# A two-layer decoder on eight cores: discarded matmuls in TensorE's pauses, and one projection moved ahead of a norm

## The chip, the cores and the metric

The kernel runs on the 8 cores of one Trainium2 chip. Every core takes 4 of the 32 sequences (256 tokens) and all the weights, and no core talks to another. The metric is the device time of the slowest core in microseconds. Three runs of the kernel before took 321.01, 315.19 and 315.56 us; the median is 315.56 us.

Engines are named as in the profile: PE is TensorE, DVE VectorE, ACT ScalarE, POOL GpSimd, SP the engine that issues all DMAs.

## The reference, cut to what matters

```
x = layernorm(x + L0_attn(x))          # linear attention, 16 heads       ("lin")
x = layernorm(x + L0_xattn(x, ctx))    # cross attention with rope        ("cross")
x = layernorm(x + L0_ffn(x))           # self attention ("self0"), then 8 experts, top 2 ("moe")
x = layernorm(x + L1_attn(x))          # grouped attention, 32 heads      ("self1", named grouped)
x = layernorm(x + L1_xattn(x, ctx))    # latent cross attention           ("query", then "latent")
x = layernorm(x + L1_ffn(x))           # ternary weights, silu            ("ffn")
```

Each line needs the whole of the one above for the same token, so the sublayers stand in a chain. Softmax, the norms and the choice of experts are done in float32.

## The kernel before, in words

A core's 256 tokens are two tiles of 128 tokens, which the code calls pairs (each is two sequences of 64). `X` holds the tokens by row, `XT` the same transposed, as PE wants its inputs. A sublayer handles pair 0 and pair 1 in a software pipeline: `pipelined` walks over the units, and each stage has a lag that says how many units behind the first it comes. The order in which the stages stand in an engine's list is the order in which that engine executes them, and an engine never overtakes a wait. Engines are tied by semaphores alone (`wait_done`: the producer has finished unit u; `wait_freed`: the consumer has released the buffer). There is no planner; all of the order is written by hand. `ps` is PSUM, 8 banks of 512 float32 per partition.

Between two sublayers the work is a chain over several engines: PE projects the heads (L904), DVE adds the residual (L216), takes the moments (L221, L225, L227), POOL raises to the power of minus one half (L236), DVE normalizes (L242, L248), PE transposes (L293), ACT copies to SBUF (L305), and PE projects for the next sublayer (L755). In these chains PE has pauses of some microseconds.

`keep_warm(bank, n)` (L726) issues n bf16 matmuls of 128x512 whose result nobody reads, into a PSUM bank that is free at that moment. The kernel before has such calls already in the attention sublayers (ahead of the transposes of the probabilities and of the values) and in the last sublayer (L729 in the profile).

What the change and the prediction touch:
- the start of cross attention: `rotate_q` on DVE (L1099 to L1105) rotates and weighs the queries of a pair; PE transposes them (L744), ACT copies them (L950), PE makes the scores with a mask matmul first (L794, L809), DVE takes the maximum (L1052) and subtracts it (L1059), ACT takes the exponential (L982). Ahead of the exponential of the first pair, ACT's list has `ternary_sum_act(0)` (L1775), which waits for the DMA of the last sublayer's weights, and a piece of splitting expert 0's weights (L1471).
- the end of cross attention: PE transposes pair 0 and pair 1 (L293, lag 3 behind `turn`), and only then comes self attention's `project` for pair 0 (L755), 16 matmuls per pair. DVE's list has, between cross and self attention, `rotate_kv_dve` (L1643 to L1649) and two pieces of `split_low` for expert 0 (L1476), and after them `spread_k` (L1117), which self attention's scores need. ACT's list has `ternary_sum_act(1)` there, ahead of the copy of pair 0's queries.
- the end of the experts: DVE accumulates (L1459), takes the moments and normalizes (L1506 to L1514), POOL raises to the power (L1520), PE transposes (L1529), `latent_keys_pe` transposes keys (L706), ACT copies (L1536), and grouped attention projects (L755) and starts folding the latent weights (L1578 on PE, L1614 on ACT, L1628 on DVE).
- the end of grouped attention: PE turns the heads of the last unit (L880), ACT copies them (L1015) after the folding work that stands ahead (L1610), PE projects (L904), the norm chain follows, PE transposes pair 0 and pair 1 (L293) into bank 6, one after the other. The second waits until DVE has read the first out of the bank (`dve_low_x`, L312). Then `query_pe` multiplies (L1673), DVE rotates (L1720) and subtracts (L1708).

## Time and profile before

| what | value |
|---|---|
| median of three runs | 315.56 us |
| the profiled execution's own time | 313.59 us |
| its span, slowest core (core 2) | 311.8 us |
| spans of the 8 cores | 308.9 to 311.8 us |
| PE busy | 246.4 us (79%) |
| DVE, ACT, POOL busy | 196.0, 131.1, 106.2 us |

The span runs from the first to the last instruction of a core; the rest of the execution's time lies outside it. Times in the profile count from the start of the span.
### The profile page before, as it was taken

To read this page: it belongs to the slowest core of one execution; us is meant where nothing else is said; L and a number is where in the kernel's file an instruction comes from. 1 tells how busy PE (TensorE), PEld (TensorE's weight loads), DVE (VectorE), ACT (ScalarE), POOL (GpSimd) and SP (SyncE) were. 2 spreads that over 40 slices of the span, in tenths; PEclk is the share of its full clock that TensorE was granted. 3 is DMA by queue.
4 is the path that set the end of the run, shared out by engine and by line. 5 is a ranking of instruction groups with operands and counts; after the bars stand their busy time and mean duration, and the time that the engine had idled before them with its cause. 6 is when DMAs were issued, how large, how long until landed. Compare 5 with 4: busy or idle time off the path is not lost.

```text
span 311.8 us, 4992 instructions; the slowest of 8 cores (308.9 to 311.8 us)
## 1 busy us (share of the span) xinstructions
PE 246.4 (79%) x1940; PEld 205.3 (66%) x1948; DVE 196.0 (63%) x383; ACT 131.1 (42%) x271; POOL 106.2 (34%) x108
## 2 busy tenths in 40 slices
PE   0566399598597899889995999899589995969883
PEld 0333146566487798888894767568389995937652
DVE  0068664784348997789884267886438871385753
ACT  0241064445374567844650338645232332134340
POOL 1070100400657856444630403007538771001100
PEclk9979779899879999999999799999659997999998
DMA  7999600000005653466944940000000000000000
GB/s 198 308 341 318 219 4 0 2 1 2 0 17 187 202 169 95 146 202 211 301 166 121 325 160 3 2 0 2 0 0 2 0 2 1 2 0 3 0 0 34
DMA packets 4007, 29.20 MB, mean 94 GB/s; under 512 B 656, under 2 KB 1424, under 8 KB 2192
## 3 DMA queue, kind: packets, MB, share of 16 engines
q1 hardware_dynamic: 3984, 28.89, 28.7%
q8 instruction: 15, 0.25, 0.3%
q14 instruction: 8, 0.07, 0.1%
HBM read 28.62 MB, written 0.26 MB: 93 GB/s over the span
## 4 chain that ended last, share of the span: by engine, by line
PE 43%; DVE 27%; issue 9%; ACT 8%; DMA 7%; POOL 4%; SPq 1%; POOLq 0%; DVEq 0%; ACTq 0%
PE ps L1368 6%; DVE big_r L1442 5%; PE ps L1673 4%; PE ps L904 4%; DMA small<-in_small 4%; PE ps L1688 3%; DMA big<-in_experts 3%; PE ps L755 3%; PE ps L865 2%; PE ps L1578 2%; DVE work L1720 2%; PE ps L1584 2%; PE ps L1383 2%; DVE mid_r L1476 2%; DVE work L1059 2%
## 5 line engine op out<-in xcount | busy, mean ns | idle before, releaser
L1368 PE MATMUL ps<-big_r,mid_r 128*128 128x256 f32 x384 | 51.5, 295 | 8.8 <-DVE mid_r L1476 7.1
L1368 PEld LDWEIGHTS ps<-big_r,mid_r 128*128 128x128 f32 x384 | 49.3, 201 | 10.8 <-DVE mid_r L1476 8.6
L236 POOL TENSOR_TENSOR stat<-stat,tables 128x2 f32<-128x2 f32 (+1 forms) x10 | 6.7, 675 | 101.1 <-DVE stat L229 66.3
L1476 POOL TENSOR_TENSOR mid_r<-big,mid_r 128x1024 fp32r<-128x1024 f32 x15 | 36.8, 2468 | 10.4 <-ACT mid_r L1471 10.4
L1442 DVE TENSOR_TENSOR big_r<-work,big_r 128x256 fp32r<-128x256 f32 x32 | 39.3, 1234 | 0.9 <-ACT big_r L1420 0.3
L1471 ACT ACTIVATE mid_r<-big 128x1024 fp32r<-128x1024 f32 x24 | 25.2, 1052 | 1.3 <-DMA big<-in_experts 1.3
L1383 PE MATMUL ps<-mid_r,big_r 128*128 128x256 f32 x192 | 24.2, 283 | 0.0
L1383 PEld LDWEIGHTS ps<-mid_r,big_r 128*128 128x128 f32 x192 | 23.6, 192 | 0.0
L1439 DVE TENSOR_TENSOR work<-work,ps 128x256 f32<-128x256 f32 x32 | 13.3, 417 | 13.2 <-ACT work L1415 9.7
L1420 ACT ACTIVATE big_r<-work 128x256 fp32r<-128x256 f32 x32 | 13.3, 415 | 19.2 <-DVE work L1439 19.0
L1720 DVE TENSOR_TENSOR work<-ps,tables 128x512 f32<-128x512 f32 x24 | 15.5, 686 | 8.1 <-PE ps L1673 7.4
L1052 DVE TENSOR_REDUCE scores_max<-ps 128x16 f32<-128x1024 f32 x10 | 12.2, 1221 | 12.8 <-PE ps L804 8.5
L1673 PE MATMUL ps<-x_high,mid_r 128*128 128x256 f32 x96 | 17.8, 308 | 1.1 <-DVE XT_r L312 1.1
L1673 PEld LDWEIGHTS ps<-x_high,mid_r 128*128 128x128 f32 x96 | 15.3, 217 | 1.5 <-issue 1.5
L982 ACT ACTIVATE work<-work 128x1024 f32<-128x1024 f32 x10 | 10.6, 1056 | 13.5 <-DVE work L1059 13.5
L1628 DVE TENSOR_TENSOR mid_r<-ps,mid_r 128x384 fp32r<-128x384 f32 x16 | 8.7, 556 | 11.9 <-ACT mid_r L1614 11.8
L1415 ACT ACTIVATE work<-ps 128x256 f32<-128x256 f32 x32 | 12.1, 379 | 9.5 <-PE ps L1368 8.9
L1736 POOL TENSOR_TENSOR work<-work 128x256 f32<-128x256 f32 x12 | 12.6, 1052 | 9.2 <-DVE work L1720 9.2
L729 PE MATMUL ps<-causal,ident_bf 128*128 128x512 bf16 x58 | 15.2, 380 | 0.5 <-issue 0.2
L1578 PE MATMUL ps<-big 128*128 128x192 f32 x64 | 14.2, 361 | 1.7 <-DVE mid_r L1628 1.7
L1578 PEld LDWEIGHTS ps<-big 128*128 128x128 f32 x64 | 11.1, 205 | 4.3 <-DVE mid_r L1628 4.2
L382 PE MATMUL ps<-XT,big 128*128 128x128 f32 x16 | 4.0, 429 | 11.4 <-DMA tables<-in_tables 11.4
(234 smaller groups left out, 498.2 us busy)
## 6 DMA issues: line engine op xcount, KB each, us to landing
big<-in_experts SPq DMA_DIRECT2D x8, 1536.0 KB, 7.9
big<-in_latent SPq DMA_DIRECT2D x2, 2048.0 KB, 15.4
big<-in_latent SPq DMA_DIRECT2D x1, 2560.0 KB, 10.9
big<-in_ffn SPq DMA_DIRECT2D x1, 2048.0 KB, 20.6
big<-in_early SPq DMA_DIRECT2D x1, 1544.0 KB, 16.0
big<-in_latent SPq DMA_DIRECT2D x1, 1536.0 KB, 9.9
small<-in_small SPq DMA_DIRECT2D x1, 964.5 KB, 12.2
big<-in_early SPq DMA_DIRECT2D x1, 768.0 KB, 6.1
```

Of the source, the lines that this page charges most:

```text
L729: nc.tensor.matmul(ps[:, bank, :], ident_bf[:, :], causal[:, :], start=True, stop=True)
L1368: mm = pe.matmul(ps[:, 2 * n + m % 2, 0:GT], w[:, kc * I + m * P:kc * I + (m + 1) * P], x_parts[:, b, kc, c * GT:(c + 1) * GT], start=y + ...
L1383: mm = pe.matmul(ps[:, 4 + t, 0:D], hidden[:, us, a, m, t * P:(t + 1) * P], expert[slot][b].down[:, m * D:(m + 1) * D], start=m + y == 0, ...
L1420: act.activation(hidden[:, us, 0, m - 1], h_full[:, (m - 1) % 2], ACT.Copy).then_inc(moe.h_high.sem, 1)
L1439: dve.tensor_tensor(h_full[:, m % 2], silu[:, m % 2], ps[:, 2 + m % 2, 0:GT], ALU.mult).then_inc(moe.h.sem, 1)
L1442: dve.tensor_tensor(hidden[:, us, 1, m - 1], h_full[:, (m - 1) % 2], hidden[:, us, 0, m - 1].bitcast(F32), ALU.subtract).then_inc(moe.h_lo ...
L1471: nc.scalar.activation(piece_of(w_parts[e % 2][:, 0], n), piece_of(raw[e % 2], n), ACT.Copy).then_inc(moe.w_high.sem, 1)
L1476: eng.tensor_tensor(piece_of(w_parts[e % 2][:, 1], n), piece_of(raw[e % 2], n), piece_of(w_parts[e % 2][:, 0], n).bitcast(F32), ALU.subtra ...
L1578: mm = pe.matmul(bank[:, kc * QC:(kc + 1) * QC], lw.wq[:, at0 * D + kc * P:at0 * D + (kc + 1) * P], lw.wkcq[:, at0 * QC:(at0 + 1) * QC], s ...
L1673: mm = pe.matmul(ps[:, 2 * t + x, 0:GT], fold_q[:, a, kc, at0:at0 + P], (x_high, XT_r)[b][:, kc, bass.ds(i * GT, GT)], start=y + kc == 0, ...
L1720: ins = dve.tensor_tensor(turned[:, t, 2 * n:2 * n + 2].rearrange("p x (b s) -> p x b s", s=S), halves_in, table, ALU.mult)
L1736: pool.tensor_tensor(turned[:, b, 0], turned[:, b, 0], turned[:, b, 1], ALU.subtract)
```

## The change: what it does

1. `keep_warm` calls are added on PE: 18 matmuls before the transposed queries of cross attention's pair 0 and 2 before pair 1's; 3 before cross attention's transposes of pair 0; 2 before those of pair 1; 12 before the transposes behind the experts and 2 before grouped attention's first projection; 6 before grouped attention's output projection of pair 1; 11 before the transposes of pair 1; 4 before the first query product.
2. Cross attention's transposes of pair 1 move behind self attention's projection of pair 0. The ACT copy of them moves into self attention, behind the copy of pair 0's queries. `ternary_sum_act(1)` moves behind the copy of pair 1's queries.
3. `rotate_kv_dve` moves behind self attention's `spread_k` of pair 0 on DVE. The two pieces of `split_low` for expert 0 move from DVE to POOL, at the start of self attention, and wait there for `rotate_kv_dve`.
4. Grouped attention's transposes of pair 0 and 1 go to banks 0 and 1 in place of bank 6, one lag earlier, and wait for the last unit's scores to be read in place of the other pair's `dve_low_x`.

```diff
-        XT_BANK = {"cross": 2, "self1": 6}
+        def xt_bank(L, p):
+            return {"cross": 2, "self1": p}.get(L.kind, 5)
...
             if L.kind == "self1":
-                wait_freed(nc.tensor, fold.x_low, unit, 1)
+                wait_done(nc.tensor, L.s.subbed, 2 * PAIRS - 1)
...
-            turn_x = turn + 3
+            turn_x = turn + (2 if kind == "self1" else 3)
...
                 if L.kind == "cross":
+                    keep_warm(5, 2 if p else 18)
                     wait_done(pe, s.xq, p)
...
                 if L.kind == "self0":
+                    if p == PAIRS - 1:
+                        keep_warm(2, 2)
+                        pe_transpose_x(cross, p, slot)
                     wait_done(pe, cross.s.xe, p)
...
                 else:
+                    if L.kind == "self1" and p == PAIRS - 1:
+                        keep_warm(3, 6)
                     wait_done(pe, s.avT, u)
...
+                if L.kind == "cross":
+                    if p == PAIRS - 1:
+                        return
+                    keep_warm(3, 3)
+                if L.kind == "self1" and p == PAIRS - 1:
+                    keep_warm(3, 11)
                 if a == L.upp - 1:
                     pe_transpose_x(L, p, slot)
...
+            def copy_last_xt(i, k):
+                if k == 0:
+                    act_copy_xt(cross, PAIRS - 1, PAIRS - 1)
...
             stages += [(exponent, g.scores)]
+            stages += [(copy_av, g.turn)] if L.kind == "latent" else [(copy_qkv, g.project)] if L.kind != "self1" else []
             if L.kind == "self0":
-                stages += [(lambda i, k: k or ternary_sum_act(1), g.project)]
-            stages += [(copy_av, g.turn)] if L.kind == "latent" else [(copy_qkv, g.project)] if L.kind != "self1" else []
+                stages += [(copy_last_xt, g.project), (lambda i, k: k and ternary_sum_act(1), g.project)]
...
                 ins.then_inc(s.kbd.sem, 1)
+                if p == 0:
+                    dve.wait_ge(cross.s.vbd.sem, PAIRS)
+                    rotate_kv_dve()
...
+            if L.kind == "self0":
+                pool.wait_ge(fold.kv.sem, 4)
+                for n in range(2):
+                    split_low(pool, moe.w_low, 0, n)
...
         def norm_pe():
+            keep_warm(1, 12)
...
                 if k == 0:
+                    keep_warm(5, 4)
                     pe.wait_ge(fold.act.sem, H1)
...
             latent_keys_pe()
+            keep_warm(1, 2)
             pe.wait_ge(norm.xe.sem, norm.xe.base + PAIRS // 2)
...
             soft_dve(cross)
-            dve.wait_ge(cross.s.vbd.sem, PAIRS)
-            rotate_kv_dve()
-            for n in range(2):
-                split_low(dve, moe.w_low, 0, n)
             soft_dve(causal_self)
```

## Rows read from the trace of the kernel before

**Rows 1.** Span and mean granted clock by core: core 7.
```profile
core 7: 310.1 us, clock 0.936
```

**Rows 2.** The page's granted clock in 40 slices of the span, in tenths.
```profile
PEclk9979779899879999999999799999659997999998
```

**Rows 3.** Window of core 2: length, PE, PEld, DVE, ACT, POOL busy (instructions), clock, DMA share, GB/s.
```profile
38.00:42.00 4.00, 3.59 (x21) 1.57 (x22) 0.34 (x2) 2.35 (x5) 0.00 (x0) 0.50 0.04 12
```

**Rows 4.** Chain of waits, core 2 (start, us, what): a matmul form at either clock.
```profile
171.54 2.35 PE ps L755 x12
185.49 1.53 PE ps L755 x12
173.89 1.29 PE ps L1578 x4
176.41 0.93 PE ps L1578 x4
227.49 7.26 PE ps L1673 x36
242.40 4.27 PE ps L1673 x36
294.05 1.73 PE ps L729 x8
```

**Rows 5.** Timeline around cross attention's start, core 2 (idle before and its releaser in brackets).
```profile
36.96 0.66 PE L744 MATMUL ps<-tables,work 128*128 128x128 f32 x2 [4.68 <-DVE work L1105]
40.08 1.91 ACT L1775 ACTIVATE up_q<-big 128x2048 bf16<-128x2048 f32 x1 [0.80 <-DMA big<-in_ffn]
41.98 1.04 ACT L1471 ACTIVATE mid_r<-big 128x1024 fp32r<-128x1024 f32 x1
44.26 1.06 ACT L982 ACTIVATE work<-work 128x1024 f32<-128x1024 f32 x1 [1.23 <-DVE work L1059]
```

**Rows 6.** The same on core 7, ACT.
```profile
43.76 1.04 ACT L982 ACTIVATE work<-work 128x1024 f32<-128x1024 f32 x1
```

**Rows 7.** Timeline from cross to self attention, core 2.
```profile
56.26 0.63 ACT L305 ACTIVATE XT<-ps,small 128x128 f32<-128x128 f32 x2 [1.65 <-PE ps L293]
58.19 0.41 DVE L248 TENSOR_SCALAR work<-work,stat 128x256 f32<-128x256 f32 x1 [0.80 <-POOL stat L236]
65.87 1.23 DVE L1052 TENSOR_REDUCE scores_max<-ps 128x16 f32<-128x1024 f32 x1 [0.25 <-PE ps L809]
```

**Rows 8.** Timeline behind the experts, core 2: first and last step of the chain.
```profile
166.99 0.48 DVE L1459 SCALAR_TENSOR_TENSOR X<-ps,cwe,X 128x256 f32<-128x256 f32 x1 [0.90 <-PE ps L1383]
170.12 0.67 PE L1529 MATMUL ps<-tables,X 128*128 128x128 f32 x4 [3.17 <-DVE X L1514]
```

**Rows 9.** Timeline from grouped attention to the query products, core 2.
```profile
220.71 2.07 PE L904 MATMUL ps<-l1a_w,work 128*128 128x256 f32 x4 [1.35 <-ACT work L1015]
224.85 0.41 DVE L242 TENSOR_SCALAR X<-work,stat 128x256 f32<-128x256 f32 x1 [0.67 <-POOL stat L236]
225.74 0.66 PE L293 MATMUL ps<-tables,X 128*128 128x128 f32 x2 [2.53 <-DVE XT_r L312]
236.77 1.29 DVE L1720 TENSOR_TENSOR work<-ps,tables 128x512 f32<-128x512 f32 x2
```

**Rows 10.** The same on core 7.
```profile
220.29 1.13 PE L904 MATMUL ps<-l1a_w,work 128*128 128x256 f32 x4 [1.35 <-ACT work L1015]
234.15 1.29 DVE L1720 TENSOR_TENSOR work<-ps,tables 128x512 f32<-128x512 f32 x2
```

**Rows 11.** DVE on core 2: one form beside POOL's L1476, and alone.
```profile
159.08 1.97 DVE L1442 TENSOR_TENSOR big_r<-work,big_r 128x256 fp32r<-128x256 f32 x1
161.49 0.42 DVE L1442 TENSOR_TENSOR big_r<-work,big_r 128x256 fp32r<-128x256 f32 x1
```

**Rows 12.** POOL on core 2: page group of the split; timeline, first use behind a pause.
```profile
L1476 POOL TENSOR_TENSOR mid_r<-big,mid_r 128x1024 fp32r<-128x1024 f32 x15 | 36.8, 2468 | 10.4 <-ACT mid_r L1471 10.4
77.45 0.72 POOL L254 TENSOR_TENSOR X<-X,work 128x256 f32<-128x256 f32 x1 [15.25 <-DVE work L216]
```

More of the change, by code:

```diff
@@ L289, in pe_transpose_x @@
             if L.kind == "self1":
-                wait_freed(nc.tensor, fold.x_low, unit, 1)
+                wait_done(nc.tensor, L.s.subbed, 2 * PAIRS - 1)
             src = xo[:, slot] if L.rms else X[:, unit, :]
             for kc in range(KC):
-                mm = nc.tensor.transpose(ps[:, XT_BANK.get(L.kind, 5), kc * P:(kc + 1) * P], src[:, kc * P:(kc + 1) * P], T.ident)
+                mm = nc.tensor.transpose(ps[:, xt_bank(L, unit), kc * P:(kc + 1) * P], src[:, kc * P:(kc + 1) * P], T.ident)
             mm.then_inc(L.s.xtr.sem, 1)
@@ L304, in act_copy_xt @@
                 dst = xe[:, slot, kc, :] if L.router else x_high[:, kc, unit * P:(unit + 1) * P] if L.kind == "self1" else XT[:, kc, bass.ds(unit * P, P)]
-                a = nc.scalar.activation(dst, ps[:, XT_BANK.get(L.kind, 5), kc * P:(kc + 1) * P], ACT.Copy, scale=scale)
+                a = nc.scalar.activation(dst, ps[:, xt_bank(L, unit), kc * P:(kc + 1) * P], ACT.Copy, scale=scale)
             a.then_inc(L.s.xe.sem, 1)
@@ L311, in dve_low_x @@
             own = slice(unit * P, (unit + 1) * P)
-            nc.vector.tensor_tensor(XT_r[:, :, own], ps[:, 6, 0:KC * P].rearrange("p (k t) -> p k t", k=KC),
+            nc.vector.tensor_tensor(XT_r[:, :, own], ps[:, unit, 0:KC * P].rearrange("p (k t) -> p k t", k=KC),
                                     x_high[:, :, own].bitcast(F32), ALU.subtract).then_inc(fold.x_low.sem, 1)
@@ L938, in copy_xt @@
                 u, us, p, slot, a = at(L, i, k)
+                if L.kind == "cross" and p == PAIRS - 1:
+                    return
                 if a == L.upp - 1:
                     act_copy_xt(L, p, slot)
+            def copy_last_xt(i, k):
+                if k == 0:
+                    act_copy_xt(cross, PAIRS - 1, PAIRS - 1)
             def copy_qkv(i, k):
```

## The prediction

> **What bounds the kernel now.** I first read the page's table of busy time. TensorE (PE) is busy for 246.4 of 311.8 us, and no other engine is busy for more than 196.0 us, so no engine is full. The chain of waits goes through PE for 43% of the span and through the short chain of engines between two sublayers each time. Then I read the granted clock in windows. Behind a pause TensorE works at 1.2 GHz for some microseconds: from 38 to 42 us the clock reads 0.50 although PE is busy for 3.59 of 4 us [rows 3]. The page's 40 slices show the same places as digits of 8 and less [rows 2]. The chain shows what that costs. The reader is to compare like with like in [rows 4]: 12 records of L755 take 2.35 us at the low clock and 1.53 at the full one, four of L1578 take 1.29 and 0.93, 36 of L1673 take 7.26 and 4.27. Last I looked at what stands beside these stretches in the timelines, since a faster PE is worth only what the next wait lets through.
>
> **Pace of an added matmul.** Eight of this form take 1.73 us at the full clock [rows 4]: 0.216 us each. They cost nothing as long as they end before the wait that follows them. The slots: 18 need 3.9 us of a 4.68 us pause [rows 5]; 12 need 2.6 us, and from the end of the last accumulation (167.5) that is 170.1, where the transposes start at 170.12 [rows 8]; 6 need 1.30 of 1.35 us [rows 9]; 11 need 2.4 of about 2.5 us (below). The 18, 12, 6 and 11 thus fill nearly the whole pause. Where the clock is at the low level already, I estimate twice the pace (0.43 us each), and then the last three calls don't fit.
>
> **Part A, start of cross attention.** The low stretch covers the transposes, the mask and the first scores. PE's 3.59 busy us in it [rows 3] shrink by at least 1.25 us (a third, as L755 does in rows 4) and at most by half, 1.8. But ACT's list has the DMA-bound sum and the split ahead of the exponential. The split ends at 43.02, the exponential starts at 44.26 [rows 5]: at most **1.24 us** come through. On core 7 the exponential starts with no idle time ahead of it, behind the split [rows 6], so there the gain is **0**: the landing of the last sublayer's weights sets it.
>
> **Part B, from cross to self attention.** Pair 0's copies end at 56.9 [rows 7]. Its projection, 16 records at the full pace of L755 (0.128 us, rows 4), takes 2.04 us, so it ends at 59.0, which is 0.8 us behind the start of pair 1's norm (58.19). Then follow 2 discarded matmuls (0.43), the transposes (0.44), the copies (0.63 with 0.1 of hand-over), pair 1's projection (2.04), mask and scores (0.4 and 1.04): 5.1 us. The first maximum comes 5.95 us behind that norm, where it was 65.87 − 58.19 = 7.68. Gain **1.7 us**. What moves with it: DVE loses two splits; POOL takes 2.47 us for one, 4.9 for both. POOL sat idle for 15.25 us ahead of the residual at 77.45 [rows 12], so they are covered three times over; if that cover were gone, the experts would start later by what is missing. `rotate_kv_dve` (under 1 us) lies between the two spreads, while PE works on pair 1. ACT's sum of 2.1 us now stands between the copy of pair 1's queries and the spreading of the values; it would end near 65.1, where the values' projection ends near 65.2, so nothing is late, with 0.1 us to spare. No DMA is issued or moved on SP; its next issue waits for POOL's third piece, which comes later than all this.
>
> The move to POOL could hold DVE up. L1442 of DVE, which reads two SBUF tiles, takes 1.97 us beside POOL's subtraction of the same kind and 0.42 alone [rows 11]. DVE's spread, maximum and subtraction in self attention take one input from PSUM, unlike L1442, so I count no loss; the upper bound, three of them held like L1442, is 4.6 us.
>
> **Part C, behind the experts.** With the clock held, the projection takes 1.53 in place of 2.35 us and the first fold product 0.93 in place of 1.29 [rows 4]. Gain **1.2 us** on core 2; core 7's low stretch covers the same work a little longer, 1.45 by the same reading. The 2 matmuls ahead of the projection (0.43) lie beside ACT's copy. The chain goes on as PE, ACT, DVE in turn, so this arrives.
>
> **Part D, grouped attention to the queries.** Against: pair 0's transposes (0.44 us) now stand ahead of the last fold products, and the output projection comes 0.44 us later. For: the projection takes 1.13 as on core 7 [rows 10] in place of 2.07 us [rows 9]; pair 1's transposes go as soon as its norm is stored (224.85 + 0.41 = 225.26) and don't wait for `dve_low_x` (225.74), 0.4 us; transposes and copies take about 1.5 in place of 1.75 us; then the products run at 1.42 us for each of three steps in place of 2.4. The fourth rotation (L1720) is DVE's steady pace from there. It starts, from the projection's start, after 0.44 + 1.17 + 2.44 + 0.05 + 1.5 + 3 × 1.42 + 1.97 (two of DVE's instructions) = 11.9 us. Before, that was 236.77 − 220.71 = 16.06 on core 2 and 234.15 − 220.29 = 13.86 on core 7. Gain **4.15** and **1.95 us**. The slot of the 11 matmuls is the norm chain, 2.44 us; they need 2.38.
>
> **Sum.** Core 2: 1.24 + 1.7 + 1.2 + 4.15 = 8.3, so 303.5 us of span. Core 7: 0 + 1.7 + 1.45 + 1.95 = 5.1, from 310.1 [rows 1] to 305.0. The slowest core decides: 311.8 − 305.0 = **6.8 us** less. The profiled execution took 313.59 us with 311.8 of span, and would take 306.8. The median of the runs shown is 2 us above that execution; I take the difference from the median: 315.56 − 6.8 = **308.8 us**.
>
> **Rivals.**
> 1. *The forecast*, 307.3 to 310.3: chance 0.45.
> 2. *Cover is short at one or two places, or the clock falls later at another.* The slots of 6, 11, 12 and the ACT sum have 0.1 us to spare or none. The pauses ahead of the experts and ahead of the latent scores stay as they are. A low stretch that catches other work costs between 0.8 us (L755's difference) and 3.0 us (L1673's, rows 4). Taking 1.8 from between: 310.6, own range up to 313. For it: the slowest of eight cores has the worst of it. Chance 0.27.
> 3. *More comes through*, since those untouched pauses fall better or the wait for the weights' DMA in part A is short: another 1.2 to 3 us, 306.4. Chance 0.17.
> 4. *The change doesn't do what it says*: constant operands, nearly all zero, might not count as work for the clock. Then only the order in part B and the bank in part D are left. The first projection would run ahead of the norm, and the rest at the low clock: about 1 us of gain, 314.6. Against: the slice from 47 to 55 us, where the kernel has such calls already, reads 9 [rows 2], though it holds other work too. Chance 0.07.
> 5. *The other side: matmuls at the low clock in part D.* On core 2 the clock was low at the output projection already (2.07 against 1.13). If it is low there again, 6 take 2.6 us of a 1.35 us slot (+1.2), 11 take 4.7 of 2.44 (+2.25), 4 take 1.7 of 1.1 (+0.6), and behind them the products run as before: +4 us. With rival 4's 1 us back it is +3: 318.6. It decides from the point where the clock reads low at the first of the 11. For it: core 2's rows; against: on core 7 the clock was full there [rows 10], and now the 6 stand in the pause ahead of it. Chance 0.03.
> 6. *A current limit.* A level between the two that lasts shows nowhere: the dense stage from 94 to 164 us reads 9 [rows 2]. If the added work brought one of 0.81, PE's 43% of the chain (134 us) would grow by 0.23, 31 us: 340 us. Chance 0.01. The Trainium skill (TensorE: Matmul & The Clock Gate, Part 1) says that a die goes to 13/16 of the clock when three of its cores run dense matmuls. By that rule the experts' stage would show it before the change; the trace disagrees: the digits there are 9, and 0.81 would print 8.
>
> **How the numbers follow.** A measurement of this kernel can tell about 2% from no change: 309.25 is the bound. Of case 1 some 0.28 lies below it, of case 2 some 0.04, of case 3 all: 0.49, rounded to 0.50 faster. Slower by over 2% (321.9) needs case 6 or a bad case 5: 0.02. The rest, 0.48, is within. The range of 306.0 to 313.0 takes in cases 1 and 3 but for their lower edge, and case 2; it leaves out cases 4 to 6 and about 0.08 more.
>
> **What would show it.** Granted clock 1.00 from 38 to 42, from 59 to 63, from 172 to 175 and from 220 to 234 us; L1673's first 36 records in 4.3 us; the first maximum of self attention 6 us behind pair 1's norm; on most cores the exponential of cross attention directly behind the split, whatever PE does. POOL's two added splits end before 70 us, and DVE's spread stays at 1.3 us for two. The forecast is wrong if L904, L293 or L1529 start later relative to what they wait for (the discarded matmuls overrun), or if the gain of one part is missing at the start of the next.

## The result: 311.6 us, and the profile after

Five runs of the changed kernel took 309.54 to 312.07 us, median **311.6 us**. The kernel before took 315.19 to 321.01 us in the five runs beside them, median 315.87 us. The ratio is 0.986, 95% interval [0.981, 0.991]: a gain of 0.9 to 1.9%, and less than the 2% bound of the prediction. Some executions, of the kernel before too, run with two or more cores at a lower clock; they are left out of all ratios, while medians and ranges hold them. The profiled execution took 311.6 us.

The page of the changed kernel: span, busy time, the granted clock in 40 slices, the chain by engine, and the group of the discarded matmuls (line, operation, busy us, mean ns).

```profile
span 309.8 us, 5141 instructions; the slowest of 8 cores (305.0 to 309.8 us)
PE 257.4 (83%) x2019; PEld 208.3 (67%) x2019; DVE 193.6 (62%) x381; ACT 130.4 (42%) x271; POOL 109.9 (35%) x110
PEclk9999975999967999999999999999999997999999
PE 47%; DVE 22%; ACT 9%; issue 8%; DMA 7%; SPq 6%; POOL 1%; POOLq 0%; DVEq 0%; ACTq 0%
L731 PE MATMUL ps<-causal,ident_bf 128*128 128x512 bf16 x135 | 34.7, 393 | 0.7 <-DVE X L1487 0.6
```

A slice is 7.7 us. Of the digits below 9 of before [rows 2], those from 171 us and from 218 to 234 us are gone, and with them most of the low clock behind the experts and in grouped attention. The one at cross attention's start, from 39 us, is still 7, and the next slice, from 46.5 us, now reads 5. There are still low ones ahead of the experts (85 to 100 us) and ahead of the latent scores (256 us). The two pages are of different cores, 2 before and 5 now. PE has 257.4 busy us where the table of before has 246.4, because of the added matmuls. The slowest core is another one, core 5, and the eight cores spread over 4.8 us where they spread over 2.9:

```profile
core 3: 305.0 us, clock 0.976
core 5: 309.8 us, clock 0.960
```

Where the time went is seen best in stretches between two instructions that every version has. I took their starts from the timelines of all eight cores. In the table, "max" is the first maximum of a sublayer's scores (L1052, now L1073), "fold" the first fold subtraction behind the experts (L1628, now L1657), "residual" the last L216 of grouped attention and "4th rotation" L1720, now L1750.

| stretch, us | before, mean of 8 (range) | after, mean of 8 (range) |
|---|---|---|
| start to last query rotation, cross | 36.79 | 37.11 |
| that rotation to max, cross | 4.15 | 2.56 |
| max to exponential | 2.94 (2.52 to 4.45) | 3.67 (2.52 to 5.52) |
| exponential to pair 1's norm | 13.93 | 14.85 (13.91 to 18.15) |
| that norm to max, self0 | 7.98 (7.62 to 8.41) | 5.80 |
| max to first expert accumulation | 41.71 | 41.92 |
| experts | 59.48 | 59.49 |
| last accumulation to fold | 9.10 (8.81 to 9.73) | 7.56 |
| fold to residual | 46.01 (core 2 47.02, others 45.86) | 46.23 |
| residual to 4th rotation | 12.99 (12.58 to 13.95) | 12.59 |
| 4th rotation to max, latent | 32.21 (31.58 to 32.73) | 31.71 (30.34 to 32.69) |
| that max to the end | 43.24 | 43.28 |
| span | 310.5 | 306.8 |

The mean span falls by 3.7 us: parts B and C bring 2.2 and 1.5, part D 0.4 less the 0.2 of the row above it, and part A nothing: its three rows are 21.0 us before and 21.1 after. Of its 1.6 us ahead of the maximum, 0.7 went to the longer wait for the exponential and 0.9 to the longer stretch behind it. The latent row's 0.5, in a stretch that the change doesn't touch, is balanced by a last rotation 0.3 us later and 0.2 ahead of the experts. The slowest core's span falls by 2.0 us only.

**Part A on core 5.** Its timeline (start, us, instruction, count, idle before and what ended it):

```profile
29.45 4.05 PE L731 MATMUL ps<-causal,ident_bf 128*128 128x512 bf16 x18
37.48 1.23 DVE L1073 TENSOR_REDUCE scores_max<-ps 128x16 f32<-128x1024 f32 x1 [2.07 <-PE ps L815]
40.15 1.91 ACT L1805 ACTIVATE up_q<-big 128x2048 bf16<-128x2048 f32 x1 [3.82 <-DMA big<-in_ffn]
44.09 1.97 PE L832 MATMUL ps<-tables,work 128*128 128x128 f32 x8 [3.73 <-ACT work L1003]
```

The 18 matmuls work: the maximum starts at 37.48, 2.56 us behind the last rotation and not 4.15. But ACT must first take the sum of the last sublayer's weights, and their DMA lands at 40.15. The exponential comes 2.85 us behind that, and PE waits 3.73 us for it with nothing to do. Windows of the same core (length, PE, PEld, DVE, ACT, POOL busy, clock, DMA share, GB/s) show what follows:

```profile
42.00:44.00 2.00, 0.00 (x0) 0.00 (x0) 0.35 (x1) 2.00 (x4) 0.00 (x0) 0.71 0.00 0
48.00:50.00 2.00, 2.00 (x34) 1.66 (x31) 0.30 (x2) 0.00 (x0) 0.00 (x0) 0.50 0.00 0
52.00:54.00 2.00, 2.00 (x16) 1.09 (x16) 0.69 (x1) 0.46 (x2) 0.00 (x0) 0.73 0.03 8
```

PE is idle in 42:44 and the clock falls; it stays at 0.50 (1.2 GHz) from 44 to 52 while PE is full, and comes back in 52:54. The stretch behind the exponential takes 18.15 us where it took 13.92. Core 5 was early: its last rotation stands at 34.92 us, 2.2 us ahead of the mean of the cores. Its exponential is still 1.9 us earlier than before (43.00 against 44.93; the last rotation was 3.3 us earlier), and the norm 2.3 us later: the low clock turned the one into the other. On core 6 of the same execution the weights landed 0.6 us earlier in the core's own time, while the maximum came 3 us later (40.49), so the exponential did not have to wait for them. PE's idle time ahead of the same transposes is 0.74 us, the clock stays up, and eight of them take 1.09 us in place of 1.97. The pause alone doesn't say whether the clock falls. In this execution it fell on the cores with 2.36, 2.73 and 3.73 us of it, and not with 1.75 or less; but 2.18 us were followed by a low stretch on core 6 of run 1 below, and 2.67 us were not on core 2 of run 4. The transposes of those two, run 1's first:

```profile
45.34 0.87 PE L832 MATMUL ps<-tables,work 128*128 128x128 f32 x6 [2.18 <-ACT work L1003]
46.35 0.87 PE L827 MATMUL ps<-tables,work 128*128 128x128 f32 x6 [2.67 <-ACT work L989]
```

And core 6 of the changed kernel, its sum with the 0.20 us ahead of it, and its transposes:

```profile
39.55 1.91 ACT L1805 ACTIVATE up_q<-big 128x2048 bf16<-128x2048 f32 x1 [0.20 <-DMA big<-in_ffn]
44.12 1.09 PE L832 MATMUL ps<-tables,work 128*128 128x128 f32 x8 [0.74 <-ACT work L1003]
```

**Part B on core 5**, where [rows 7] stood:

```profile
59.91 2.05 PE L761 MATMUL ps<-XT,big 128*128 128x128 f32 x16 [0.71 <-ACT XT L307]
61.15 0.41 DVE L248 TENSOR_SCALAR work<-work,stat 128x256 f32<-128x256 f32 x1 [0.80 <-POOL stat L236]
61.80 0.59 PE L731 MATMUL ps<-causal,ident_bf 128*128 128x512 bf16 x2
63.32 2.05 PE L761 MATMUL ps<-XT,big 128*128 128x128 f32 x16 [0.72 <-ACT XT L307]
64.77 4.69 POOL L1504 TENSOR_TENSOR mid_r<-big,mid_r 128x1024 fp32r<-128x1024 f32 x2
65.41 1.29 DVE L1138 TENSOR_TENSOR work<-ps,tables 128x512 f32<-128x512 f32 x2 [1.33 <-PE ps L761]
66.95 1.23 DVE L1073 TENSOR_REDUCE scores_max<-ps 128x16 f32<-128x1024 f32 x1 [0.25 <-PE ps L815]
```

Both projections take 2.05 us, the full pace. The maximum comes at 66.95, 5.80 behind the norm at 61.15. POOL's two splits take 4.69 us from 64.77 to 69.46, and the spread beside them keeps its 1.29 us for two.

**Part C**, where [rows 8] stood (7.56 us on all cores):

```profile
168.91 2.76 PE L731 MATMUL ps<-causal,ident_bf 128*128 128x512 bf16 x12 [0.58 <-DVE X L1487]
171.51 0.66 PE L1558 MATMUL ps<-tables,X 128*128 128x128 f32 x4
172.92 1.60 PE L761 MATMUL ps<-XT,l1a_w 128*128 128x128 f32 x12
175.93 1.02 DVE L1657 TENSOR_TENSOR mid_r<-ps,mid_r 128x384 fp32r<-128x384 f32 x2 [4.25 <-ACT mid_r L1643]
```

The 12 fill the pause to its end; the transposes start 3.14 us behind the last accumulation (168.37), as the 3.13 of [rows 8]. The projection takes 1.60 us, near the 1.53 of [rows 4].

**Part D**, where [rows 9] stood:

```profile
220.99 1.13 PE L912 MATMUL ps<-l1a_w,work 128*128 128x256 f32 x4
221.95 4.91 PE L731 MATMUL ps<-causal,ident_bf 128*128 128x512 bf16 x22
224.18 0.41 DVE L242 TENSOR_SCALAR X<-work,stat 128x256 f32<-128x256 f32 x1 [0.66 <-POOL stat L236]
226.70 0.38 PE L295 MATMUL ps<-tables,X 128*128 128x128 f32 x2
234.74 1.29 DVE L1750 TENSOR_TENSOR work<-ps,tables 128x512 f32<-128x512 f32 x2
```

The record says x22, not x11. DVE has stored the norm at 224.18 + 0.41 = 224.59, and the transposes that need it start at 226.70, behind the last discarded matmul: 2.1 us lost. The call stands ahead of the test for the pair's last unit, and its own test (`p == PAIRS - 1`) holds for two units of grouped attention. 22 in 226.70 − 221.95 = 4.75 us are 0.216 us each.

### The profile page after: what moved, and what is told of

Same layout as the page of the kernel before. It is cut to its first block, busy times and chain, and to the rows that moved or that the text cites. A ratio compares the mean times of both kernels' runs of the same rounds, so it can differ in the third digit from the quotient of the medians.

```text
span 309.8 us, 5141 instructions; the slowest of 8 cores (305.0 to 309.8 us)
## 1 busy us (share of the span) xinstructions
PE 257.4 (83%) x2019; PEld 208.3 (67%) x2019; DVE 193.6 (62%) x381; ACT 130.4 (42%) x271; POOL 109.9 (35%) x110
## 4 chain that ended last, share of the span: by engine, by line
PE 47%; DVE 22%; ACT 9%; issue 8%; DMA 7%; SPq 6%; POOL 1%; POOLq 0%; DVEq 0%; ACTq 0%
PE ps L1396 9%; DMA big<-in_ffn 7%; DVE big_r L1470 5%; PE ps L731 5%; SPq L2021 4%; PE ps L912 4%; PE ps L1703 3%; PE ps L1718 3%; PE ps L1411 3%; PE ps L871 3%; PE ps L761 2%; PE ps L832 2%; DVE work L1750 2%; PE ps L1613 2%; PE ps L1607 2%
## 5 line engine op out<-in xcount | busy, mean ns | idle before, releaser
L1396 PE MATMUL ps<-big_r,mid_r 128*128 128x256 f32 x384 | 52.7, 300 | 7.4 <-DVE mid_r L1504 6.4
L1396 PEld LDWEIGHTS ps<-big_r,mid_r 128*128 128x128 f32 x384 | 50.5, 206 | 9.4 <-DVE mid_r L1504 7.6
L1504 POOL TENSOR_TENSOR mid_r<-big,mid_r 128x1024 fp32r<-128x1024 f32 x17 | 41.4, 2451 | 10.1 <-ACT mid_r L1499 10.1
L1470 DVE TENSOR_TENSOR big_r<-work,big_r 128x256 fp32r<-128x256 f32 x32 | 38.4, 1205 | 0.9 <-ACT big_r L1448 0.2
L731 PE MATMUL ps<-causal,ident_bf 128*128 128x512 bf16 x135 | 34.7, 393 | 0.7 <-DVE X L1487 0.6
L731 PEld LDWEIGHTS ps<-causal,ident_bf 128*128 128x128 bf16 x135 | 13.2, 101 | 13.6 <-issue 1.2
L1073 DVE TENSOR_REDUCE scores_max<-ps 128x16 f32<-128x1024 f32 x10 | 12.2, 1222 | 11.2 <-PE ps L810 8.5
L1750 DVE TENSOR_TENSOR work<-ps,tables 128x512 f32<-128x512 f32 x24 | 15.5, 686 | 5.3 <-PE ps L1703 4.3
L832 PE MATMUL ps<-tables,work 128*128 128x128 f32 x80 | 12.4, 306 | 5.3 <-ACT work L1003 3.7
L832 PEld LDWEIGHTS ps<-tables,work 128*128 128x128 f32 x80 | 10.4, 158 | 9.2 <-ACT work L1003 5.0
L1703 PE MATMUL ps<-x_high,mid_r 128*128 128x256 f32 x96 | 15.8, 282 | 0.2 <-DVE XT_r L314 0.2
L1657 DVE TENSOR_TENSOR mid_r<-ps,mid_r 128x384 fp32r<-128x384 f32 x16 | 8.6, 555 | 10.6 <-ACT mid_r L1643 10.1
L1607 PE MATMUL ps<-big 128*128 128x192 f32 x64 | 12.3, 336 | 2.8 <-DVE mid_r L1657 2.8
```

The lines of the kernel that those rows point to most:

```text
L731: nc.tensor.matmul(ps[:, bank, :], ident_bf[:, :], causal[:, :], start=True, stop=True)
L832: mm = pe.transpose(ps[:, 2 + half, n * P:(n + 1) * P], sd[:, us, (4 * half + n) * P:(4 * half + n + 1) * P], T.ident)
L1396: mm = pe.matmul(ps[:, 2 * n + m % 2, 0:GT], w[:, kc * I + m * P:kc * I + (m + 1) * P], x_parts[:, b, kc, c * GT:(c + 1) * GT], start=y + ...
L1470: dve.tensor_tensor(hidden[:, us, 1, m - 1], h_full[:, (m - 1) % 2], hidden[:, us, 0, m - 1].bitcast(F32), ALU.subtract).then_inc(moe.h_lo ...
L1504: eng.tensor_tensor(piece_of(w_parts[e % 2][:, 1], n), piece_of(raw[e % 2], n), piece_of(w_parts[e % 2][:, 0], n).bitcast(F32), ALU.subtra ...
L1607: mm = pe.matmul(bank[:, kc * QC:(kc + 1) * QC], lw.wq[:, at0 * D + kc * P:at0 * D + (kc + 1) * P], lw.wkcq[:, at0 * QC:(at0 + 1) * QC], s ...
```

## The experiments

Runs carry the numbers 1 to 10 of their labels. Each edit is shown as a short diff to the kernel named; stretches are those of the table above, and times of single cores are of the profiled execution.

### 1. The 11 matmuls once (run 1)

```diff
# to the changed kernel
-                if L.kind == "self1" and p == PAIRS - 1:
+                if L.kind == "self1" and u == 2 * PAIRS - 1:
                     keep_warm(3, 11)
```

> The changed kernel with the 11 discarded matmuls ahead of grouped attention's pair 1 transposes issued once. The stage test stands ahead of the test for the pair's last unit, so they are issued for two units, 22 in all. Theory (part D's gain is eaten by the second 11): the transposes follow the stored norm at once, the stretch from the residual (L216) to the fourth rotation falls from 12.6 to about 10.5 us on every core, and the time falls by 2.1 us against the changed kernel. Rival (part D was sized wrongly, DVE's or ACT's pace sets the fourth rotation, and the extra matmuls lie beside it): the stretch stays within 0.3 us of 12.6. Second rival (fewer matmuls let the clock fall): the transposes come early, but a low clock shows between 222 and 234 us and the stretch is 12 us or more.

Measured: median 312.51 us (310.0 to 320.69), ratio to before 0.989 [0.986, 0.993]. The stretch from the residual to the fourth rotation is 10.58 to 10.60 us on all cores in place of 12.59. Core 4:

```profile
221.42 2.54 PE L731 MATMUL ps<-causal,ident_bf 128*128 128x512 bf16 x11
224.12 0.44 PE L295 MATMUL ps<-tables,X 128*128 128x128 f32 x2 [0.16 <-DVE X L242]
232.21 1.29 DVE L1750 TENSOR_TENSOR work<-ps,tables 128x512 f32<-128x512 f32 x2
```

So the overrun cost 2.00 us, one for one, and without it PE waits 0.16 us for the norm, as a filled pause should look. But the total did not fall, and there the expectation missed. In this execution the last sublayer's weights landed at 40.65 to 42.93 us (39.55 to 41.15 in that of the changed kernel), and five cores show the low stretch of part A: 15.4 to 17.1 us from the exponential to the norm. Part A as a whole takes 21.8 us here in the mean and took 21.1. That accounts for 0.7 of the 2.0 us in this execution. In the mean of the eight cores the last query rotation comes 0.75 us later than in the changed kernel's execution, and the stretch from the fourth rotation to the latent maximum takes 0.5 us more, though the edit touches neither: together these use up the gain. The other executions have no trace. It made part A the next thing to test.

### 2. Without part A's matmuls (run 2), and without any (run 3)

```diff
# to the changed kernel (run 2)
-                    keep_warm(5, 2 if p else 18)
# and all other added keep_warm calls: 3, 2, 6, 11, 12, 4, 2 (run 3)
```

> The changed kernel without the 18 and 2 discarded matmuls at the start of cross attention. Theory (the DMA of the last sublayer's weights, through ACT's list, sets the first exponential, and a PE that is early waits for it and loses its clock): the first maximum comes 4.15 us behind the last rotation as before the change, and the exponential comes at the DMA's landing plus 2.85 us or 2.5 us behind the maximum, whichever is later; the stretch from the exponential to pair 1's norm is 13.9 us on all eight cores, with none at 15.5 or more. The time against the changed kernel is between 2 us less and 1 us more. Rival (part A brings its 1.2 us): the time is 1 us or more above the changed kernel's, on all cores.

Run 2: 311.11 us, ratio 0.984 [0.980, 0.988], which is the changed kernel's 0.986 within the intervals. The maximum is 4.14 us behind the rotation again, and the exponential to the norm takes 13.92 to 14.19 on all cores: no core has the low stretch behind the exponential. Part A as a whole takes 21.2 us in the mean. What the 18 gain ahead of ACT's wait they lose behind it.

> The changed kernel without any of the added discarded matmuls: only the order (projection of pair 0 ahead of the norm of pair 1, splits on POOL, banks 0 and 1). By stretches, as the stages stand in a chain. Theory: from pair 1's norm to self attention's first maximum 6 to 7 us (5.8 with the matmuls, 7.7 to 8.4 before the change); from the last accumulation to the first fold subtraction 8.8 to 9.7 as before the change (7.56 with them); from the residual to the fourth rotation about 12 us. The time lies 1 to 2.5 us below the kernel before. Rival (the order is worth nothing without the clock): the time is that of the kernel before within 0.5 us, and the first stretch is 7.7 or more.

Run 3: 313.81 us, ratio 0.993 [0.991, 0.996]. What is left are the new order, POOL's splits and the banks, 0.7%. The low clock is back at all four places, though not on every core; windows of core 0 at the last three:

```profile
58.00:61.00 3.00, 3.00 (x16) 3.00 (x16) 0.83 (x4) 0.00 (x0) 0.69 (x1) 0.50 0.00 0
171.00:176.00 5.00, 4.68 (x20) 4.28 (x21) 0.06 (x1) 1.19 (x4) 1.34 (x3) 0.50 1.01 385
226.00:231.00 5.00, 3.47 (x15) 3.10 (x16) 0.82 (x2) 2.48 (x10) 1.00 (x1) 0.50 0.00 0
```

The fold comes 9.39 us behind the accumulation (mean of 8), the norm to self attention's maximum takes 6.88 (5.42 to 8.21), the residual to the fourth rotation 12.86, where about 12 was expected. With the matmuls the first two are 7.56 and 5.80. So matmuls of constants with a discarded result do hold the clock, and in part B the order brings 7.98 − 6.88 = 1.10 us and the matmuls 1.08. The 5.42 us are core 5's, on which the clock stayed up there without them: PE's transposes of pair 1 follow the projection at once, so the 2 matmuls that the change puts between them cost the 0.4 us that they last, on a core that would have kept its clock.

### 3. The matmuls alone, in the order of before (run 4)

```diff
# to the kernel before
+                    keep_warm(5, 2 if p else 18)        # cross: queries
+                    keep_warm(3, 8 if p else 3)         # cross: transposes of pair 0 and 1
+                        keep_warm(3, 6)                 # as in the change
+                    keep_warm(3, 11)                    # once
+            keep_warm(1, 12)
+                    keep_warm(5, 4)
+            keep_warm(1, 2)
```

> The kernel before with discarded matmuls alone: 18 and 2, 3 and 8 ahead of cross attention's two transposes, 12 and 2, 6, 11 once, 4; the order, the banks and the splits as before. Theory: from pair 1's norm to self attention's first maximum about 6.5 us, from the last accumulation to the fold 7.56, from the residual to the fourth rotation about 11 us, since pair 1's transposes still wait for DVE. The time lies 3 to 5 us below the kernel before. Rival (the order brings most of the gain): under 2 us below it.

Measured: median 322.72 us; no execution is left for a ratio, and the 3 to 5 us that were expected stay open. Cores 0 to 3 of the profiled one have spans of 305.0 to 309.2 us and mean clocks of 0.957 to 0.976. On them the norm to self attention's maximum takes 6.89 us, so the matmuls alone bring the other 1.09 of part B. The fold to the residual takes 45.85, the residual to the fourth rotation 10.99. Against run 1 (46.22 and 10.59) the banks thus bring 0.40 us, and moving the transposes ahead of the fold costs 0.37: together nothing.

On the other die cores 4 and 5 read 0.81 through the experts, and core 6 did not (1.00 from 120 to 160 us); core 4's window, and the spans:

```profile
120.00:160.00 40.00, 39.52 (x288) 38.55 (x287) 32.40 (x45) 25.82 (x46) 20.43 (x12) 0.81 0.56 192
```
```profile
core 4: 318.1 us, clock 0.873
core 5: 318.5 us, clock 0.876
core 6: 306.1 us, clock 0.971
```

### 4. ACT takes the exponential first

Theory: part A's gain is blocked by ACT's wait for the weights, and PE's pause behind that wait lets the clock fall. Rival: part A has no more to give, as its slots are too short for the clock.

```diff
# to run 1's kernel (run 5); to the changed kernel (run 6)
-                stages += [(lambda i, k: k or ternary_sum_act(0), g.scores), (lambda i, k: k or split_high_act(0, 0), g.scores),
-                           (lambda i, k: k and split_high_act(0, 1), g.out)]
+                stages += [(lambda i, k: k and split_high_act(0, 1), g.out)]
             stages += [(exponent, g.scores)]
+            if L.kind == "cross":
+                stages += [(lambda i, k: k and ternary_sum_act(0), g.scores), (lambda i, k: k and split_high_act(0, 0), g.scores)]
```

> The changed kernel with the 11 discarded matmuls once, and with ACT's sum over the last sublayer's weights (which waits for their DMA) and expert 0's first split moved behind the exponential of cross attention's pair 1. Theory (the DMA's landing holds ACT, PE waits for the exponential, and the clock falls on the cores where the wait is long): the first exponential comes 2.52 us behind the first maximum on all eight cores, the stretch from it to pair 1's norm is 13.9 to 14.5 us on all, no low clock between 42 and 55 us, and the time is 1.5 to 4 us below that of the kernel with the 11 once, 3.5 to 6 us below the changed kernel. Rival (the clock falls there for another cause, such as PE's own pauses in cross attention): the exponential comes early, but stretches of 15.4 us or more stay on some cores. Second rival (ACT's sum now holds up the copies of pair 0): the stretch from exponential to norm grows to 16 us on all cores.

> The changed kernel with the ACT move alone (the sum and the first split behind pair 1's exponential), and the 11 discarded matmuls issued twice as in the changed kernel. Theory: the stretches of cross attention as in the kernel with both edits (2.52 us from maximum to exponential, about 13.9 us to the norm), and from the residual to the fourth rotation 12.6 us, so the two edits add up. Rival (they interact through the clock): one of these differs by more than 0.3 us.

Run 5: 307.89 us (305.92 to 319.33), ratio 0.969 [0.965, 0.974]. Run 6, a single time: 308.65 us. In both the exponential comes 2.52 us behind the maximum on all eight cores, and the norm 14.2 us behind that, 0.3 us more than the 13.9 of the cores without a low stretch. In neither does a core show a low clock from 42 to 70 us. Part A takes 19.29 us in the mean, in place of 21.1. Core 3 of run 5, ACT and then PE, and its window from 42 us:

```profile
43.45 1.06 ACT L1003 ACTIVATE work<-work 128x1024 f32<-128x1024 f32 x1 [3.67 <-DVE work L1081]
46.80 1.89 ACT L1806 ACTIVATE up_q<-big 128x2048 bf16<-128x2048 f32 x1
44.55 1.09 PE L832 MATMUL ps<-tables,work 128*128 128x128 f32 x8 [0.74 <-ACT work L1003]
42.00:70.00 28.00, 24.47 (x243) 16.54 (x237) 19.12 (x37) 16.77 (x37) 7.38 (x7) 1.00 0.01 1
```

ACT now waits for DVE alone, the sum starts 3.3 us behind the exponential without an idle time ahead of it, and PE's transposes take 1.09 us. The rival falls.

### 5. The same, without part A's matmuls (run 10)

```diff
# to run 5's kernel
-                    keep_warm(5, 2 if p else 18)
```

> The kernel with the ACT move and the 11 once, without the 18 and 2 discarded matmuls at the start of cross attention. Theory (part A is worth its matmul time only when ACT does not wait for the DMA): the first maximum comes 4.15 us behind the last rotation in place of 2.56, the exponential 2.52 us behind it, so the norm of pair 1 and all behind it come 1.6 us later relative to the rotation than with the matmuls, and the time is about 1.6 us higher. Rival (the low clock also reaches the transposes and values): the stretch from exponential to norm is longer than 14.3 us on some cores and the loss over 2 us.

Measured: 309.46 and 309.11 us in the two executions that count, 319.12 as the median of all five; no ratio is given. Rotation to maximum 4.14 us, then 2.52, then 14.2 to 14.66: 21.06 in the mean against run 5's 19.29. The rival came true in a small part: on four cores the last stretch is longer than 14.3 us, where the low clock ahead of it lasts until 44.4 to 45.4 us. The 20 matmuls of part A are worth 1.8 us as soon as ACT doesn't wait, which is what run 2 could not show.

### 6. The two splits back on DVE (run 7)

```diff
# to run 1's kernel
                 if p == 0:
                     dve.wait_ge(cross.s.vbd.sem, PAIRS)
                     rotate_kv_dve()
+                    for n in range(2):
+                        split_low(dve, moe.w_low, 0, n)
...
-            if L.kind == "self0":
-                pool.wait_ge(fold.kv.sem, 4)
-                for n in range(2):
-                    split_low(pool, moe.w_low, 0, n)
```

> The changed kernel with the 11 once, and with the two splits of expert 0 on DVE as before, behind the rotation of keys and values within self attention, in place of POOL. Theory (the move to POOL is what keeps pair 1's spread on time): DVE's spread of pair 1 waits for 2.35 us of splits, and from pair 1's norm to self attention's first maximum it takes 6.5 to 7 us in place of 5.80. Rival (the splits fit beside PE's projection on either engine): 5.8 us, and no difference anywhere.

Measured: 308.94 us, one time. The norm to the maximum takes 6.33 us on all cores against 5.80, a little less than the 6.5 expected. Core 6:

```profile
58.11 0.41 DVE L248 TENSOR_SCALAR work<-work,stat 128x256 f32<-128x256 f32 x1 [0.81 <-POOL stat L236]
60.95 2.36 DVE L1502 TENSOR_TENSOR mid_r<-big,mid_r 128x1024 fp32r<-128x1024 f32 x2
63.23 1.27 DVE L1138 TENSOR_TENSOR work<-ps,tables 128x512 f32<-128x512 f32 x2
64.43 1.21 DVE L1073 TENSOR_REDUCE scores_max<-ps 128x16 f32<-128x1024 f32 x1
```

The splits end 0.53 us too late for the second spread, though they are DVE's 1.2 us each and lie in a pause for the rest. The move to POOL is worth 0.53 us. The spread takes the same 1.27 to 1.29 us whether POOL splits beside it or not.

### 7. The pauses that the change left alone

```diff
# to run 5's kernel (run 8)
+                if L.kind == "self0":
+                    keep_warm(3, 1 if p else 3)     # ahead of its transposes
...
+                keep_warm(3, 3)                     # ahead of each product of the router
...
                 wait_freed(pe, qry.out, u, 1, 2)
                 pe.wait_ge(fold.act.sem, H1 + 8 + 2 * k + 2)
                 pe.wait_ge(fold.low.sem, fold.low.base + 2 * k + 2)
+                if u == 3:
+                    wait_done(pe, qry.mult, 11)
+                    keep_warm(0, 13)
...
+            keep_warm(1, 2)                         # ahead of the experts
# run 9: as run 8, the 13 (with their wait) ahead of those three waits
```

> The kernel of the ACT move and the 11 once, with more discarded matmuls: in self attention 3 and 1 ahead of the two transposes, 3 ahead of each routing product, 2 ahead of the experts' first product, and 13 ahead of the last key product of the query stage, where PE waits for 3.2 us. Theory (the pauses that the change left open cost the clock too): no low clock at 79 to 90 us and at 252 to 262 us; from the fourth rotation to the latent maximum 30.3 us on all cores in place of 31.7 to 32.7; from self attention's first maximum to the experts' first accumulation 0.5 to 1.5 us less than 41.3 to 42.9. Rival (behind self attention the experts' start is bound by ACT, POOL and the expert DMA): the clock stays up at 79 to 90 us, and that stretch is unchanged within 0.3 us.

Run 8: 309.2 us, ratio 0.975 [0.971, 0.979], worse than run 5. Core 0, PE:

```profile
251.01 2.98 PE L731 MATMUL ps<-causal,ident_bf 128*128 128x512 bf16 x13 [3.22 <-ACT qts L1796]
253.64 3.22 PE L1725 MATMUL ps<-work_r,big_r 128*128 128x256 f32 x24
```

I had put the 13 behind the wait that makes the pause. PE idles for 3.22 us and then runs them: the fourth rotation to the latent maximum takes 33.05 to 35.99 us, where run 5 has 31.8 to 32.7. As in part D, matmuls outside the pause are paid in full. Ahead of the experts the matmuls do less than was expected: no core reads low between 75 and 87 us any more, where all do in run 5, but all do between 88 and 98 us, and the stretch from self attention's maximum to the first accumulation takes 41.5 us in the mean where run 5 has 42.1.

> As the kernel with more discarded matmuls, but the 13 of the query stage stand ahead of the wait for the copies of the third key product, where PE's pause of 3.2 us is, and no longer behind it. Theory (they cost 2.6 us before because they ran behind the pause): the last key product starts with no more than 0.1 us of delay, the stretch from the fourth rotation to the latent maximum is 30.3 us on all eight cores, no low clock shows between 248 and 262 us, and the time is 1 to 2.5 us below that of the kernel with the ACT move and the 11 once. Rival (the clock falls there though the pause is filled): stretches of 31.7 or 32.7 us stay on some cores.

Run 9: **303.52 us** (302.94 to 304.34) beside 317.44 us of the kernel before, ratio 0.956 [0.953, 0.960]. Core 1, PE, and the page's span and clock:

```profile
247.52 2.98 PE L731 MATMUL ps<-causal,ident_bf 128*128 128x512 bf16 x13
250.89 3.13 PE L1725 MATMUL ps<-work_r,big_r 128*128 128x256 f32 x24 [0.40 <-ACT qts L1796]
```
```profile
span 301.6 us, 5169 instructions; the slowest of 8 cores (300.4 to 301.6 us)
PEclk9979999999997999999999999999999999999998
```

Now the 13 lie in the pause, 0.40 us of it is left (0.1 was expected), and the stretch takes 30.34 us on every core. The spans of the eight cores lie within 1.2 us, where run 5's lie within 5.5. Beside the changed kernel this is 8 us less, from three things: ACT's order, the 11 once, and the filled pauses ahead of the experts and the latent scores. In the mean of the eight cores the span falls by 5.6 us: 1.8 in part A, 2.0 in part D, 1.4 ahead of the latent scores, 0.5 ahead of the experts. The rest is that the slowest core is now 0.4 us above the mean and no longer 3.0. The kernel before, measured beside each of the two, has medians of 315.87 and 317.44 us, so the ratio is the better measure.

## Why the prediction came out as it did

The median of 311.6 us lies in the range (306.0 to 313.0), 2.8 us above the forecast of 308.8, and outside the forecast case's own 307.3 to 310.3. Rival 2 is what came true: a cover was short, and the clock fell at a later place. That the median still lies in the range owes something to luck. The forecast took 6.8 us off; the medians differ by 4.3 us (315.87 to 311.6), and the slowest spans of the two profiled executions by 2.0 (311.8 to 309.8).

- **Pace, 0.216 us per matmul**: right. The 22 give 0.216.
- **Part A**: the step that failed. The sum took 0 as the floor, for a core on which ACT's work on the weights sets the end (core 7). The step looked at ACT's path only up to the exponential. It did not ask what PE does once it is early and ACT is not: it idles, 3.73 us on core 5, and the clock falls under the dense work behind the wait. The gain of 0 to 1.24 us that was worked out became −0.1 us in the mean (21.0 to 21.1). Three cores lost 1.6 to 4.2 us to the low clock, and one of them is now the slowest. The line "on most cores the exponential of cross attention directly behind the split, whatever PE does" held on six of the eight; its cost was missing. The runs without the 18 and 2, with ACT's order changed, and with both show it from three sides.
- **Part B**: right, 5.80 us where 5.95 was worked out. Core 2 gained 1.9 (7.68 to 5.79), against 1.7. Of the mean's 2.18 the order brings 1.10 and the held clock 1.08 (runs 3 and 4). No loss from POOL beside DVE, as argued: the spread reads one input from PSUM and stays at 1.29 us. POOL ends at 69.46, before the 70 that was named. Taking the two splits off DVE, which the sum left without a price of its own, is worth 0.53 us (run 7).
- **Part C**: right, 7.56 us on all cores; 1.2 us were forecast for core 2 and 1.25 came (8.81 to 7.56), 1.45 for core 7 and 1.51 came (9.07 to 7.56).
- **Part D**: a step failed, by reading the diff and not the trace. "11 matmuls, 2.38 us in a slot of 2.44" took the call to be issued once. It is issued for two units, and this cost 2.00 us: core 7's 1.95 came down to 0.1 (12.69 to 12.59), less 0.37 for the moved transposes, and core 2's 4.15 to 2.2 in all. The mechanism was right: with 11 the rotation comes 232.21 − 220.45 = 11.76 us behind the projection, where 11.46 (11.9 less the 0.44) was worked out, so 0.3 us more (the terms of that sum add up to 11.83, not 11.9), and 36 products run in one stretch at the full clock. The two small terms, −0.4 for the bank and +0.44 for the moved transposes, measured −0.40 and +0.37.
- **Rival 4** (constant operands don't count as work): refuted by run 3 against the changed kernel. The order alone was put at about 1 us; measured are 0.7%, some 2 us.
- **Rival 5** (low clock in part D): it did not occur; PE had the full clock at 220 us on all cores.
- **Rival 6** (a limit of 0.81): not seen in the changed kernel's profiled execution, where core 5 reads 1.00 through the experts. Run 4's execution shows the level on cores 4 and 5 and not on core 6 of the same die, and there it costs 10 to 12 us of span against cores 6 and 7, not the 31 of the estimate: it lasts from 65 to 224 us, and the experts take 61.5 us in place of 59.5. The Trainium skill (TensorE: Matmul & The Clock Gate, Part 1) has this as a limit of a whole die under load on three of its cores. The level agrees (0.81); here all eight cores of the changed kernel do the same dense work without it, and in run 4 it holds two cores of the die. What brings it on isn't settled by these runs.
- **The sum.** The forecast stood on a slowest core of 305.0 us of span; it is 309.8. Without the low stretch of part A cores 0, 1 and 5 would have ended at 306.0, 306.3 and 305.6 (their spans less what they exceed 13.92 by), and the slowest would be core 6 with 306.8: 3.0 us. The 11 issued twice are 2.0. Both together give 304.8. The kernels in which these are mended, and in which part A's own gain comes through as well, bear it out roughly: slowest spans of 306.9 with ACT's order alone, and 306.2 with the 11 once as well, where cores that meet the pauses differently still differ by 5.5 us.

## What to carry to other kernels

When work is made to arrive earlier, follow the engine past its next wait: if it will wait for another engine's DMA there, the time is lost and the clock can fall under what comes behind, so take foreign work out of that engine's list first. Discarded matmuls belong ahead of the wait that makes the pause, as many as fit; count in the trace how often the call is issued, since each one over the slot costs its full time, and one that stands where the engine does not wait costs it as well. Compare stretches between fixed instructions, core by core: here the part that cost 4.2 us on one core was invisible in five others.

## What the runs showed of the hardware

- ACT's sum of the last sublayer's weights started, behind their transfer, at 39.7 to 41.7 us on the eight cores of the kernel before, at 39.6 to 41.2 in the changed kernel, at 40.7 to 42.9 in run 1 and at 40.9 to 43.6 in run 3. One transfer thus lands up to 4 us apart, counted from the start of each core's span, more than most parts of this change are worth.
- In run 4 two cores of a die are at a granted clock of 0.81 from 65 to 224 us, but for short stretches at 0.50, while core 6 of the same die reads 1.00 from 120 to 160 us.
- A pause of PE of 2.18 us was followed by a low stretch (core 6 of run 1), one of 2.67 us was not (core 2 of run 4).
- DVE's spread with one PSUM input takes 1.29 us beside POOL's subtraction and 1.27 without it, where the form with two SBUF inputs takes 1.97 and 0.42 [rows 11].
